# A second DRAIN on GpSimd, between its last gather and the gates

### What does this kernel compute?

```python
T = edge_table.reshape(n, n, h)
agg = jnp.einsum('ij,jh,ijh->ih', adj, node_features, T)
gi = agg @ w_ih.T + b_ih
gh = node_features @ w_hh.T + b_hh
...
r = jax.nn.sigmoid(ir + hr)
z = jax.nn.sigmoid(iz + hz)
nn_ = jnp.tanh(in_ + r * hn)
return (1.0 - z) * nn_ + z * node_features
...
x = _layernorm(x + gnn_0(x, adj, ...), axis=-1)
x = _layernorm(x + gnn_1(x, adj, ...), axis=-1)
```

### What does the change do?

One instruction is put into GpSimd's program, a DRAIN, after the loop that issues the second kind of gathers and ahead of the loop that makes `one_z`. Nothing else is changed; the DRAIN at the end of the block stays.

```diff
                 pool.wait_ge(s_row_ready, u + 1)
                 gather_batch(A_ALL + j, lambda k: s_row[:, first + k:first + k + 1])
 
+            pool.drain()
             for h in range(HALVES):
                 half = half_of(h)
                 pool.wait_ge(tanh_z, h + 1)
```

### What does the profiler show before the change?

The page is one execution under the profiler, slowest core; times in us unless marked ns, Lnnn a source line. Parts: engine busy times, 40 slices in busy tenths (PEclk is TensorE's granted clock), DMA queues, the critical chain, the costliest instruction groups (busy, mean ns, idle before and its releaser), DMA issues.

```text
span 233.3 us, 3623 instructions
## 1 busy us (share of the span) xinstructions
PE 147.3 (63%) x1333; PEld 98.9 (42%) x1335; DVE 127.0 (54%) x242; ACT 113.4 (49%) x229; POOL 114.3 (49%) x140
## 2 busy tenths in 40 slices
PE   1018123014925997579595693998798999989810
PEld 0015100002813984447273360865364555755800
DVE  5885710000069229999999909566785100296740
ACT  4996100001599307455647071198580995336700
POOL 5677777761574146555627375075455400041820
PEclk9999555555685799758798578599999999999985
DMA  5999921220792746795869284786981100000010
GB/s 166 313 389 395 355 70 45 56 56 3 241 367 70 258 149 214 214 340 209 299 211 378 64 294 150 270 295 218 344 296 48 34 1 3 0 0 1 3 45 0
DMA packets 22034, 40.03 MB, mean 172 GB/s; under 512 B 3280, under 2 KB 4816, under 8 KB 22016
## 3 DMA queue, kind: packets, MB, share of 16 engines
q1 hardware_dynamic: 18592, 32.78, 39.7%
q0 software_dynamic: 3424, 7.02, 10.6%
HBM read 39.52 MB, written 0.26 MB: 171 GB/s over the span
## 4 chain that ended last, share of the span: by engine, by line
PE 49%; issue 25%; DVE 16%; ACT 3%; DMA 2%; POOLq 0%; POOL 0%; SPq 0%; DVEq 0%; ACTq 0%
PE ps_agg L999 24%; PE ps_r L943 8%; DVE t_dense L427 8%; PE ps_z L943 6%; DMA x_facts<-in_x 2%; PE ps_b L906 2%; DVE rows L433 1%; DVE s_top L495 1%; PE ps_a L925 1%; PE ps_sx L906 1%; DVE scratch L633 1%; ACT scratch L759 1%; PE ps_z L887 1%; DVE perm L639 1%; PE ps_agg L954 1%
## 5 line engine op out<-in xcount | busy, mean ns | idle before, releaser
L999 PE MATMUL ps_agg<-hot,rows 128*128 128x200 f32 (+1 forms) x214 | 68.0, 463 | 23.7 <-issue 23.7
L357 POOL DMA_INDIRECT rows<-in_T,idx x64 | 60.8, 950 | 42.1 <-issue 17.4
L427 DVE TENSOR_TENSOR t_dense<-t_dense,ps_x 128x1024 f32<-128x1024 f32 x56 | 66.0, 1214 | 9.4 <-DMA t_dense<-in_T 6.1
L999 PEld LDWEIGHTS ps_agg<-hot,rows 128*128 128x128 f32 x214 | 44.5, 224 | 40.4 <-issue 30.8
L357 POOL DMA_INDIRECT rows<-in_T,s_row x43 | 40.6, 943 | 38.5 <-PE ps_agg L999 20.7
L943 PE MATMUL ps_r<-t_dense,adj_d 128*4 128x128 f32 x512 | 27.4, 331 | 25.1 <-issue 23.9
L711 ACT ACTIVATE hot<-ps_key,s_sel 128x400 f32<-128x400 f32 x43 | 22.3, 592 | 25.4 <-PE ps_agg L999 17.2
L715 ACT ACTIVATE hot<-hot,ones 128x800 f32<-128x800 f32 (+2 forms) x30 | 33.9, 1129 | 1.0
L711 ACT ACTIVATE hot<-ps_key,top 128x200 f32<-128x200 f32 x64 | 21.9, 425 | 22.1 <-PE ps_agg L999 22.1
L943 PEld LDWEIGHTS ps_r<-t_dense,adj_d 128*4 128x4 f32 x512 | 15.6, 98 | 38.2 <-issue 35.7
L943 PE MATMUL ps_z<-t_dense,adj_d 128*4 128x128 f32 x384 | 17.0, 295 | 8.4 <-issue 5.1
(11 more groups left out here) (185 smaller groups left out, 163.0 us busy)
## 6 DMA issues: line engine op xcount, KB each, us to landing
t_dense<-in_T SPq DMA_DIRECT2D x56, 512.0 KB
adj_j<-in_adjT SPq DMA_DIRECT2D x4, 256.0 KB, 4.8
rows<-in_T,idx POOLq DMA_INDIRECT x64
adj_i<-in_adj SPq DMA_DIRECT2D x1, 1024.0 KB
rows<-in_T,s_row POOLq DMA_INDIRECT x43
x_facts<-in_x SPq DMA_DIRECT2D x1, 256.0 KB, 3.9
x_t<-in_xT SPq DMA_DIRECT2D x1, 256.0 KB
out_x<-t_dense SPq DMA_DIRECT2D x4, 64.0 KB, 1.5
```

What stands on the lines that cost most here:

```text
L357: return pool.indirect_dma_start(to, None, T, bass.IndirectOffsetOnAxis(ap=at, axis=0))
L427: dve.tensor_tensor(t_dense[:, b, :, :], t_dense[:, b, :, :], ps_x[:, :].unsqueeze(1).to_broadcast([P, BLOCK, TILES * H]), ALU.mult).then_ ...
L999: last = pe.matmul(ps_agg[:, columns], rows[:, g % ROW_BUFFERS, k, :], hot[:, g % HOT_BUFFERS, k, 0:columns.stop - columns.start], start=F ...
```

### How fast was the old version?

| | before |
|---|---|
| time, median of 3 runs (lowest to highest) | 237.24 us (236.85 to 238.52) |
| profiled execution, its own time | 235.21 us |
| profiled execution, span | 233.3 us |
| busy: TensorE matmul, VectorE, ScalarE, GpSimd | 147.3, 127.0, 113.4, 114.3 us |
| GpSimd's gathers, busy | 60.8 us (64 of the first kind), 40.6 us (43 of the second) |
| last busy instruction of any engine ends | 224.65 us |
| last output transfer issued, median time to its landing | 224.7 us, 1.5 us |

### What was predicted before the run?

TensorE, adding up gathered batches, was taken to bound the kernel where the change acts, and GpSimd's last DRAIN its end. Ending at 226.4 plus 0.1 instead of 233.3 saves 6.8 us: 237.2 - 6.8 = 230.4 us, range 229.5 to 234.5.

### What happened to the run time?

The kernel now needs 2.7% less time.

The kernel with the second DRAIN takes 230.61 us (median of 10 runs, 227.72 to 233.48), the kernel before on the same chip 236.2 us (10 runs, 234.27 to 238.75). The ratio is 0.9729, with a 95% interval of 0.9668 to 0.979: faster by 5.0 to 7.8 us. Some runs of either kernel are slower than its fastest by more than 1.5%, and the ratio compares the means of the others, so it isn't the quotient of the two medians (0.976). The profiled execution took 230.06 us with a span of 228.2 us, against 235.21 and 233.3 before.

What follows compares the result with a forecast made beforehand.

Steps and rivals of the forecast that it cites:

- the last 6.9 us wait for the DRAIN alone: Program's end: SyncE reaches its DRAIN at 226.4 us, but meets the others at 233.3, waiting only for GpSimd's 9.45 us DRAIN.
- the 9.3 us between the DRAIN at the program's start (0.17 us) and that at its end: GpSimd's DRAINs: 9.3 us is work left by 107 gathers; done once, early, it leaves the last DRAIN 0.2 to 1 us.
- the strongest rival: Any DRAIN after the first gather costs a fixed 9.45 us; time stays at 237.2 us; within 1% had chance 0.19.
- it fits into the gap: GpSimd's 18.16 us gap before `one_z`: the new DRAIN ends by 195.2 or 197.6 us, at least 6 us ahead.
- in case the DRAIN first waits for the last gather's rows: Behind the last gather: the new DRAIN starts at 188.1 us instead of 185.7 and ends by 197.6 instead of 195.2.
- The rival with a slower end: New DRAIN takes twice 9.45 us, ends 0.7 us behind `one_z`'s start, last DRAIN unchanged: 237.9 us; no separate chance given.
- the sum: End of the program: 226.4 plus 0.1 us for the meeting against 233.3, 6.8 us less, so 237.2 becomes 230.4 us.

### Why was the prediction right?

It forecast 230.4 us, faster by 6.8 us, and the measured median is 230.61, 5.6 us below the 236.2 of the kernel before (by the ratio, 5.0 to 7.8). That the two times agree within 0.2 us is in part luck: the forecast started from 237.2 us, 1.0 more than the 236.2 of the ten runs, and took off 1.2 us more than the medians differ by. The effect itself is best seen in the profile, where it is 6.67 us.

**The cause.** The end of this program waited for one instruction. GpSimd's DRAIN at the end of the block took 9.45 us, began at 223.7 us and held up the end of the span until 233.3, while SyncE, the next latest, had been ready since 226.4. The DRAIN does work that the 107 indirect gathers leave behind on GpSimd, about 82 ns for each. The added DRAIN does this work in a gap of 18 us in which GpSimd had nothing else to do and TensorE set the pace (it was busy for 18.07 of the 18.10 us from 187.3 to 205.4); the last DRAIN then takes 0.69 us and hides behind the output's landing. From the last busy instruction to the end it was 8.65 us before and is 1.98 after, 6.67 us less.

**That the last 6.9 us wait for the DRAIN alone** held. With the added DRAIN as GpSimd's very last instruction, where nothing hides it, it took 9.45 us, the one behind it 0.04, and the time was that of before (236.24 against 235.86 us, ratio 0.9933 to 1.0043). So a second DRAIN as such doesn't bring the gain; its place does.

**That the 9.3 us between the DRAIN at the program's start (0.17 us) and that at its end are the gathers' work, done once,** held in kind and was 0.5 us too large: 0.69 us of the last DRAIN stay when no gather is new to it, mostly because it is shown from 223.7 us and the inverse square root ahead of it runs until 224.27, so the gathers' share is 8.76 us. The step could have failed: the strongest rival was a fixed price of any DRAIN behind gathers, with no gain at all. The last DRAIN, always in the same place behind the same instruction, decides it by the number of gathers since the DRAIN before:

| gathers since the DRAIN before | kernel | last DRAIN, us | per gather over 0.686, ns |
|---|---|---|---|
| 0 | after | 0.686 | |
| 0 | four added DRAINs, the last of them in the same gap | 0.699 | |
| 1 | DRAIN ahead of the last gather | 0.781 | 95 |
| 43 | DRAIN between the two kinds | 4.211 | 82 |
| 107 | before | 9.450 | 82 |

The two rows without a gather differ by 13 ns, so the 95 ns of a single gather say no more than that it costs about as much as one of many.

The work doesn't pass by waiting either. In the kernel before the DRAIN began 38 us behind the last gather and still took 8.9 us behind the instruction ahead of it; right behind the last gather, in the kernel after, it took 8.8.

**That it fits into the gap** held: it ended at 196.07 us, 9.4 us ahead of `one_z`. The forecast had allowed up to 2.4 us more, in case the DRAIN first waits for the last gather's rows. With 107 gathers to work off no such wait showed. It may be there and overlap with the work: where only 8 and 16 gathers were new, DRAINs ended 4.7 and 2.1 us behind the last gather, 0.8 and 0.9 us behind its last packet.

**The rival with a slower end,** a new DRAIN of twice the length that delays `one_z`, didn't come: it took 9.97 us, 1.2 of them shared with the last gather.

**What the sum left out** is how much single executions differ. The two profiled spans are 5.1 us apart and not 6.7, since the execution after was 1.57 us late before it had reached the new instruction; runs of the kernel before alone are spread over 234.27 to 238.75 us.

The Trainium skill, in "VectorE: DVE Perf Modes", section "The DRAIN you can't avoid", tells the DRAINs of a kernel's start and end from those of VectorE's pipeline, and gives them as about 12 ns, constant, on all five engines. SyncE's agrees with it here, 13 ns at the end, and so do those of four engines at the program's start, 7 to 10 ns. The others at the end don't: 616 ns on ScalarE, 1188 on TensorE, 384 on VectorE, and 9450 or 686 on GpSimd. By that figure there would have been nothing at the end to win; the measurement decides. The Trainium skill, in "DMA: Bandwidth & Descriptors", section "SWDGE vs HWDGE vs iDMA", says that the transfers which GpSimd issues have their descriptors written into rings by its own cores. A cost on GpSimd that grows by the gather is compatible with that; what exactly the DRAIN does in its 82 ns no trace here shows, nor whether it goes by the instruction or by the row, as every gather had 128 rows.

### What carries over to other kernels?

Look at the end of the span apart from the chain of waits, which starts from the last busy instruction: list the DRAINs of the block's end with their starts and lengths, and see which engine meets the others last. Where that is GpSimd and it has issued many indirect gathers, count 82 ns for each (measured at the end with 43 and 107 gathers of 128 rows, and in the stream with 64 and 106: 82 and 83 ns) and put a DRAIN into the first gap behind the last gather that is long enough. Where no gap holds all of it, a part can be taken earlier: a DRAIN behind 64 of the 107 gathers already cut the wait at the end from 6.9 to 1.7 us. It isn't free, as it holds back the gathers behind it, and what that costs the whole kernel isn't shown: the four runs took 228.65 to 234.73 us.

### What did the runs show that was not expected?

- The cost per gather is even: 82 ns at 43 and at 107 gathers, and a single gather still showed, as 95 ns.
- A DRAIN in the middle of a busy stream costs more than the gathers' share: behind 8 new gathers, with the DMA engines full, it held GpSimd 4.7 us behind the last of them instead of 0.7, behind 16, with no other transfers moving, 2.1 us instead of 1.3, and behind 40 it took 4.6 us instead of 3.3. The first two are put down to a wait for the rows to land by the times of the packets; the third is open.
- A DRAIN's start in the trace can lie ahead of work that was issued before it: with 8 gathers it is shown from 9.5 us although gathers ran until 16.89. Its length alone, 12.1 us, would be read as two and a half times its cost.
